# Layer-0 attention: normalisation moved into the 512-token slabs, and the later heads sent through the front/tail pipe

## The chip, the cores and the metric

The kernel runs as one program on the 8 cores of one Trainium2 chip. Core i computes sample i of the batch and no core talks to another. The metric is the device time in microseconds (us) of the slowest core.

## The reference, cut to what matters

Two layers, each an attention part and a feed-forward part on the layer-normed input, joined as `x = x + attention * silu(ffn)`. The change lies in the attention of layer 0:

```python
xn = _layernorm(x, axis=-1)
q = (xn @ Wq.T + bq)   # the same for k and v; 16 heads of 64
scores = jnp.einsum('bhqd,bhkd->bhqk', q, k) / math.sqrt(hd)
scores = jnp.where(causal, scores, -jnp.inf)
attn = jax.nn.softmax(scores, axis=-1)
out = jnp.einsum('bhqk,bhkd->bqhd', attn, v)
s = out.reshape(b, s, d) @ Wo.T + bo
x = x + s * g          # g comes from the feed-forward part
```

One core has 2048 tokens of 1024 features.

## The kernel before, in words

The program is four phases with a barrier between them: `phase_l0f` (feed-forward of layer 0), `phase_l0a` (its attention), `phase_l1f` and `phase_l1a` (layer 1). Only `phase_l0a` is touched. It does this:

1. It loads four weight matrices in eight pieces each (line 476) and casts them to bf16 on ACT (ScalarE, L477).
2. **Normalisation.** For all 16 tiles of 128 tokens, one after the other, it loads `x` into one of two buffers `xwork` (tile `l0a_xw`), normalises (`emit_ln`, L187 to L212: a square with a running sum on ACT that writes its unneeded output to `swork`, tile `l0a_sw`; then small steps on DVE, VectorE, and a cast to `x_bf`), transposes eight 128x128 blocks on PE (TensorE, L298) and copies them into `xn_fm` on ACT (L305). `xn_fm` holds all 2048 tokens.
3. **Four slabs** (`t4`, 512 tokens each). A slab makes projections for q and k (8 chunks each, 8 matmuls a chunk on PE at L314, bias on DVE at L506) and v (L520), then goes through 4 query tiles `qt` times 16 heads, then through the output projection of its four token tiles (bias L732, times the gate L737, plus `x` L740, store of `x1` from `swork`).

A head has two closures made by `mk()`. The **front** multiplies q by k into PSUM (PE, L314), takes the row maximum (DVE), and exponentiates (ACT) into the probability buffer `Pb` (tile `l0a_p`). For `qt` under 8 all keys fit one PSUM tile. From `qt` 8 on the front has a first part of 1024 keys (L589 maximum, L592, L595 exponential) and a second one with the rest and the diagonal block (L606 to L626, L630, L636, L641). The **tail** merges the two sums (L664, L667 on ACT, L670 to L679), scales `Pb` (L682, L686), transposes it on PE (L298) through PSUM into `PT` (ACT, L305), multiplies by v (PE, L314, output `l0a_pspr`), and copies the 64x128 result into `a_col` (ACT, L708). `a_col` is the same memory as `q_col` (tile `l0a_qcol`): a head's output overwrites its own queries.

`Pipe` (depth 1) sets the order in which the closures are written: `push` writes the front of head h+1 and then the tail of head h. Before the change, heads of `qt` under 8 are pushed, with `par = h % 2` choosing a half of `Pb` and of `PT`; heads from `qt` 8 on flush the pipe and write front and tail one after the other, always into the first 2048 columns.

All instructions go through `Em.op`, which puts each on its engine's list in the order written; an engine works its list in order. `Em.op` also works out the semaphore waits. It knows a slice only as one interval of element numbers:

```python
lo = int(ap.offset)
for step, cnt in list(ap.ap):
    span += abs(int(step)) * (int(cnt) - 1)
hi = lo + span + 1
```

The partition step is a row's length, so a slice over all 128 partitions reaches from its first column in partition 0 to its last column in partition 127. Two such slices of one tile overlap by this count whatever their columns are: the two halves of `Pb`, of `PT`, of `sdm` and of `mrow` (the row statistics of a head) count as one place. The queries of even heads lie in partitions 0 to 63 and those of odd heads in 64 to 127, and these two are apart. PSUM tiles count whole.

DMAs are issued by SP (SyncE), also in the order written (L126; the waits are on L143).

Of the kernel before, what the change touches and what calls it, by code (L numbers as in the profile page):

```python
# [9 lines left out]
BF16 = mybir.dt.bfloat16  # L10
AF = mybir.ActivationFunctionType
ALU = mybir.AluOpType
# [3 lines left out]
T = 2048  # L16
D = 1024
NT = T // 128
# [156 lines left out]
P = 128  # L175
# [259 lines left out]
def phase_l0a(nc, em, es, dd, C):  # L435
# [10 lines left out]
    borep = sb("borep", [P, D])  # L446
    xn_fm = sb("xnfm", [P, 8 * T], BF16)
    k_fm = sb("kfm", [P, 8 * T], BF16)
    v_tm = sb("vtm", [P, 16 * 1024], BF16)
    q_col = sb("qcol", [P, 8 * 512], BF16)  # L450
    a_col = q_col
    Pb = sb("p", [P, 2048], BF16)
    PT = sb("pt", [P, 2048], BF16)
    sdm = sb("sdm", [P, 256])
# [28 lines left out]

    for tt in range(NT):
        stg = xwork[tt % 2]
        em.dma("sp", stg, dd["x"][tt * 128:(tt + 1) * 128, :], tag=f"xa{tt}")
        emit_ln(em, stg, x_bf[:], lns, si=tt)
        dst3 = xn_fm[:, :].rearrange("p (c n) -> p c n", c=8)[:, :, tt * 128:(tt + 1) * 128]
        emit_tp8(em, x_bf[:], ps_tp[tt % 2], dst3, ident)

    scale = 1.0 / 8.0
    for t4 in range(4):
        tl = t4 * 512
        for c in range(8):
            for which, wsb, dstcol in [(0, wq_sb, q_col), (1, wk_sb, k_fm)]:
                ps = ps_pr[c % 2]
                emit_mm(em, ps[:],
                        [(wsb[:, d * D + c * 128:d * D + (c + 1) * 128],
                          xn_fm[:, d * T + tl:d * T + tl + 512]) for d in range(8)],
                        tag=f"prj{which}.{t4}.{c}")  # L500
# [9 lines left out]
        for ts4 in range(4):  # L510
            tt = t4 * 4 + ts4
            for half in range(2):
                ps = ps_pr[half]
                emit_mm(em, ps[:],
                        [(xn_fm[:, d * T + tt * 128:d * T + (tt + 1) * 128],
                          wv_sb[:, d * D + half * 512:d * D + half * 512 + 512])
# [8 lines left out]
        for qq in range(4):  # L525
            qt = t4 * 4 + qq
            kpre = qt * 128
            for h in range(H):
                def mk(h=h, qt=qt, qq=qq, kpre=kpre):
# [20 lines left out]
                    def front():  # L550
# [37 lines left out]
                        else:  # L588
# [6 lines left out]
                            em.op("act", lambda e: e.activation(  # L595
                                out=Pb[:, 0:1024], in_=ps_s0[:], func=AF.Exp,
                                scale=scale, bias=mb, accum_out=z_A),
                                ins=[ps_s0[:], mb], outs=[Pb[:, 0:1024], z_A])
                            for lo in range(0, b_len, 512):
# [29 lines left out]
                            if b_len:  # L629
                                em.op("act", lambda e: e.activation(  # L630
                                    out=Pb[:, 1024:1024 + b_len],
                                    in_=ps_s1[:, 0:b_len], func=AF.Exp,
                                    scale=scale, bias=mb, accum_out=z_d),
                                    ins=[ps_s1[:], mb],
                                    outs=[Pb[:, 1024:1024 + b_len], z_d])
# [5 lines left out]
                            em.op("act", lambda e: e.activation(  # L641
                                out=Pb[:, kpre:kpre + 128], in_=sdmh, func=AF.Exp,
                                scale=scale, bias=mb, accum_out=z_d),
                                ins=[sdmh, mb], outs=[Pb[:, kpre:kpre + 128], z_d])

                    def tail():
# [16 lines left out]
                        else:  # L663
# [18 lines left out]
                            em.op("dve", lambda e: e.tensor_scalar(  # L682
                                out=Pb[:, 0:1024], in0=Pb[:, 0:1024], scalar1=alz,
                                scalar2=None, op0=ALU.mult),
                                ins=[Pb[:, 0:1024], alz], outs=[Pb[:, 0:1024]])
                            em.op("dve", lambda e: e.tensor_scalar(  # L686
                                out=Pb[:, 1024:kpre + 128],
                                in0=Pb[:, 1024:kpre + 128], scalar1=zr,
                                scalar2=None, op0=ALU.mult),
                                ins=[Pb[:, 1024:kpre + 128], zr],  # L690
                                outs=[Pb[:, 1024:kpre + 128]])
                        nblk = qt + 1
# [764 lines left out]
```

How the kernel before makes its waits and increments, by code:

```python
            def body(e):  # L140
                for it in self.items[stream]:
                    if it[0] == "w":
                        e.wait_ge(sems[it[1]], it[2])
                    else:
                        _, fn, dom, inc, tag = it
                        instr = fn(e)
                        instr.then_inc(sems[dom], inc)
```

## Time and profile before

| | us |
|---|---|
| median of 2 runs | 11452.45 |
| the two runs | 11418.08 and 11486.82 |
| the profiled execution | 11414.11 |
| span of its slowest core, first to last instruction | 11412.6 |
| layer-0 attention in it, first load of a weight to last store (about) | 3858 to 7459 |
| busy in the whole span: DVE / PE / ACT | 4480 / 3968 / 2159 |

The profile is of one execution on one core. Times in a timeline count from the start of the span. An instruction's idle time in brackets is that of its engine just before it, with the instruction that ended it.

### The profile page before, as it was taken

To read this page: it belongs to the slowest core of one execution; us is meant where nothing else is said; L and a number is where in the kernel's file an instruction comes from. 1 tells how busy PE (TensorE), PEld (TensorE's weight loads), DVE (VectorE), ACT (ScalarE), POOL (GpSimd) and SP (SyncE) were. 2 spreads that over 40 slices of the span, in tenths; PEclk is the share of its full clock that TensorE was granted. 3 is DMA by queue.
4 is the path that set the end of the run, shared out by engine and by line. 5 is a ranking of instruction groups with operands and counts; after the bars stand their busy time and mean duration, and the time that the engine had idled before them with its cause. 6 is when DMAs were issued, how large, how long until landed. Compare 5 with 4: busy or idle time off the path is not lost.

```text
span 11412.6 us, 84655 instructions; the slowest of 8 cores (11393.0 to 11412.6 us)
## 1 busy us (share of the span) xinstructions
PE 3968.4 (35%) x19680; PEld 1935.2 (17%) x19680; DVE 4480.4 (39%) x11136; ACT 2159.3 (19%) x4476; POOL 335.5 (3%) x416
## 2 busy tenths in 40 slices
PE   0000001333333222324222433339644454444544
PEld 0000000111111011112111222227411111111111
DVE  7777766444444232223333333321033333333332
ACT  1111111111111222121222223311211111111111
POOL 0000000000000000000000000000001001011011
PEclk9999999666666555656555655569855555655655
DMA  0000000000000200000000000030200000000000
GB/s 25 26 24 23 24 18 13 4 6 4 4 6 4 79 21 4 18 0 23 1 0 1 23 1 1 1 114 20 84 15 1 30 1 1 30 1 1 30 1 19
DMA packets 54654, 199.26 MB, mean 17 GB/s; under 512 B 5888, under 2 KB 6176, under 8 KB 54176
## 3 DMA queue, kind: packets, MB, share of 16 engines
q1 hardware_dynamic: 54176, 193.85, 5.1%
q8 instruction: 182, 2.98, 0.1%
q14 instruction: 296, 2.42, 0.1%
HBM read 160.27 MB, written 33.55 MB: 17 GB/s over the span
## 4 chain that ended last, share of the span: by engine, by line
DVE 36%; PE 30%; issue 13%; ACT 13%; DMA 3%; DVEq 2%; POOL 2%; ACTq 0%; SPq 0%; POOLq 0%
DVE l0f_qb L263 6%; DVE l0f_qb L269 6%; PE l1a_psm L314 5%; PE l0a_pspr L314 4%; PE l0f_psab L314 3%; PE l0f_psdn L314 3%; ACT l0a_pt L305 3%; PE l0a_pss L314 2%; PE l0a_pstp L298 2%; PE l1a_pso L314 2%; DVEq L143 2%; DVE l0f_qb L285 2%; DVE l0f_qam L242 1%; PE l1f_psg L314 1%; PE l1f_psu L314 1%
## 5 line engine op out<-in xcount | busy, mean ns | idle before, releaser
L298 PE MATMUL l0f_pstp<-cstb_sb,l0f_scrb 128*128 128x128 bf16 x1008 | 136.1, 305 | 2956.1 <-DVE l0f_scrb L290 2956.1
L298 PE MATMUL l0a_pstp<-cstb_sb,l0a_p 128*128 128x128 bf16 x2176 | 272.7, 307 | 1705.7 <-DVE l0a_p L686 1140.9
L263 DVE TENSOR_SCALAR l0f_qb<-l0f_qy 128x512 bf16<-128x512 f32 (+1 forms) x1848 | 694.8, 412 | 300.7 <-ACT l0f_qy L257 215.2
L269 DVE TENSOR_TENSOR l0f_qb<-l0f_qb 128x512 bf16<-128x512 bf16 (+1 forms) x1584 | 652.9, 412 | 140.1 <-DVE l0f_qb L263 3.0
L298 PEld LDWEIGHTS l0f_pstp<-cstb_sb,l0f_scrb 128*128 128x128 bf16 x1008 | 93.4, 134 | 3016.9 <-issue 3016.9
L298 PEld LDWEIGHTS l0a_pstp<-cstb_sb,l0a_p 128*128 128x128 bf16 x2176 | 213.2, 139 | 1752.8 <-issue 1752.8
L589 DVE TENSOR_REDUCE l0a_mrow<-l0a_pss 128x1 f32<-128x1024 f32 x128 | 156.8, 1225 | 770.2 <-PE l0a_pss L314 769.9
L305 ACT ACTIVATE l0a_pt<-l0a_pstp 128x1024 bf16<-128x1024 bf16 (+7 forms) x384 | 297.7, 775 | 726.2 <-PE l0a_pstp L298 706.8
L257 ACT ACTIVATE l0f_qy<-l0f_qz 128x512 f32<-128x512 f32 (+1 forms) x264 | 161.3, 611 | 1344.3 <-DVE l0f_qz L253 1344.3
L413 DVE TENSOR_TENSOR l0f_scrf<-l0f_scrf,l0f_psab 128x512 f32<-128x512 f32 x96 | 61.8, 644 | 838.7 <-PE l0f_psab L314 830.5
L314 PE MATMUL l0a_pspr<-l0a_pt,l0a_vtm 128*64 128x128 bf16 x2176 | 277.7, 310 | 319.9 <-ACT l0a_pt L305 319.9
L314 PE MATMUL l0a_pss<-l0a_kfm,l0a_qcol 64*128 64x512 bf16 (+3 forms) x832 | 341.7, 443 | 131.8 <-ACT l0a_qcol L708 64.9
L314 PE MATMUL l0f_psdn<-l0f_wdq,l0f_scrb 128*128 128x512 bf16 x704 | 314.8, 624 | 87.6 <-ACT l0f_scrb L305 87.6
L314 PEld LDWEIGHTS l0a_pspr<-l0a_pt,l0a_vtm 128*64 128x64 bf16 x2176 | 224.5, 168 | 379.3 <-issue 379.3
L1165 PE MATMUL l1a_pstp<-cstb_sb,l1a_pw 128*128 128x128 bf16 x512 | 74.9, 301 | 580.4 <-POOL l1a_pw L1157 580.4
L801 DVE TENSOR_TENSOR l1f_h3fm<-l1f_sg,l1f_psu 128x256 bf16<-128x256 f32 x192 | 80.9, 421 | 410.3 <-PE l1f_psu L314 403.8
L595 ACT ACTIVATE l0a_p<-l0a_pss,l0a_mrow 128x1024 bf16<-128x1024 f32 x128 | 142.7, 1115 | 502.2 <-DVE l0a_mrow L592 499.3
L558 DVE TENSOR_TENSOR l0a_sdm<-l0a_pss,cstf_sb 128x128 f32<-128x128 f32 x128 | 37.4, 292 | 500.9 <-PE l0a_pss L314 497.2
L314 PE MATMUL l0f_psab<-l0f_wgq,l0f_xqfm 128*128 128x512 bf16 (+1 forms) x768 | 222.6, 444 | 1.3 <-ACT l0f_xqfm L305 1.3
L1152 DVE TENSOR_REDUCE l1a_mrow<-l1a_pw 128x2 f32<-128x512 bf16 x128 | 87.8, 686 | 331.2 <-ACT l1a_pw L1148 331.2
L993 DVE TENSOR_SCALAR l1a_tphi<-l1a_psm,cstf_sb 128x512 bf16<-128x512 f32 (+1 forms) x128 | 95.3, 745 | 283.1 <-PE l1a_psm L314 271.4
L314 PE MATMUL l1f_psg<-l1f_xnfm,l1f_wg 128*128 128x256 bf16 x1536 | 199.9, 273 | 1.4 <-ACT l1f_xnfm L305 1.4
(244 smaller groups left out, 8478.9 us busy)
## 6 DMA issues: line engine op xcount, KB each, us to landing
l0a_xw<-x SPq DMA_DIRECT2D x32, 512.0 KB, 4.8
l1a_xw<-x SPq DMA_DIRECT2D x32, 512.0 KB, 4.8
l0f_scrf<-wg SPq DMA_DIRECT2D x22, 512.0 KB, 4.1
l0f_scrf<-wu SPq DMA_DIRECT2D x22, 512.0 KB, 4.1
l0f_scrf<-wd SPq DMA_DIRECT2D x16, 512.0 KB, 3.9
l0f_scrf<-x SPq DMA_DIRECT2D x16, 512.0 KB, 3.8
g<-l0f_scrf SPq DMA_DIRECT2D x16, 512.0 KB, 2.6
l0a_gw<-g SPq DMA_DIRECT2D x16, 512.0 KB, 4.3
```

Of the source, the lines that this page charges most:

```text
L143: e.wait_ge(sems[it[1]], it[2])
L242: em.op("dve", lambda e: e.tensor_reduce(out=amax, in_=src3, axis=AX.X, op=ALU.max, apply_absolute_value=True), ins=[src], outs=[amax])
L257: em.op("act", lambda e: e.activation(out=y, in_=z, func=AF.Abs), ins=[z], outs=[y])
L263: em.op(eng, lambda e: e.tensor_scalar(out=dstb, in0=y, scalar1=MID[j], scalar2=WJ[j], op0=ALU.is_gt, op1=ALU.mult), ins=[y], outs=[dstb])
L269: em.op(eng, lambda e: e.tensor_tensor(out=dstb, in0=a, in1=bb, op=ALU.add), ins=[a, bb], outs=[dstb])
L285: em.op("dve", lambda e: e.tensor_tensor(out=b1.rearrange("p (f b) -> p f b", b=16), in0=b0.rearrange("p (f b) -> p f b", b=16), in1=scale ...
L298: last = e.transpose(ps_tp[:, j * 128:(j + 1) * 128], in_=src_bf[:, j * 128:(j + 1) * 128], identity=ident)
L305: if evac != "act" else e.activation(out=dst3, in_=src3, func=AF.Copy),
L314: last = e.matmul(ps_ap, lhsT=l, rhs=r, start=(start and i == 0), stop=(stop and i == n - 1))
L589: em.op("dve", lambda e: e.tensor_reduce(out=m_A, in_=sA[:, 0:1024], axis=AX.X, op=ALU.max), ins=[sA[:]], outs=[m_A])
L595: em.op("act", lambda e: e.activation(out=Pb[:, 0:1024], in_=ps_s0[:], func=AF.Exp, scale=scale, bias=mb, accum_out=z_A), ins=[ps_s0[:], m ...
L993: e.tensor_scalar(out=tph, in0=ps_m0[0:w, :], scalar1=sqap, scalar2=None, op0=ALU.mult),
```

## The change

Three things. The normalisation of a slab's four tiles is written at the head of that slab, and `xn_fm` shrinks from 2048 to 512 columns a chunk, so that each slab overwrites it. `Pb` and `PT` grow from 2048 to 4096 columns, with a half of 2048 for even and for odd heads at every `qt`. Heads from `qt` 8 on are pushed through the pipe like the others. No instruction is added or taken away.

```diff
-    xn_fm = sb("xnfm", [P, 8 * T], BF16)
+    xn_fm = sb("xnfm", [P, 8 * 512], BF16)
...
-    Pb = sb("p", [P, 2048], BF16)
-    PT = sb("pt", [P, 2048], BF16)
+    Pb = sb("p", [P, 4096], BF16)
+    PT = sb("pt", [P, 4096], BF16)
...
-    for tt in range(NT):
-        stg = xwork[tt % 2]
-        em.dma("sp", stg, dd["x"][tt * 128:(tt + 1) * 128, :], tag=f"xa{tt}")
-        emit_ln(em, stg, x_bf[:], lns, si=tt)
-        dst3 = xn_fm[:, :].rearrange("p (c n) -> p c n", c=8)[:, :, tt * 128:(tt + 1) * 128]
-        emit_tp8(em, x_bf[:], ps_tp[tt % 2], dst3, ident)
...
     for t4 in range(4):
         tl = t4 * 512
+        for loc in range(4):
+            tt = t4 * 4 + loc
+            stg = xwork[tt % 2]
+            em.dma("sp", stg, dd["x"][tt * 128:(tt + 1) * 128, :], tag=f"xa{tt}")
+            emit_ln(em, stg, x_bf[:], lns, si=tt)
+            dst3 = xn_fm[:, :].rearrange("p (c n) -> p c n", c=8)[:, :, loc * 128:(loc + 1) * 128]
+            emit_tp8(em, x_bf[:], ps_tp[tt % 2], dst3, ident)
...
-                    if qt < 8:
-                        sA = (ps_s0, ps_s1)[par]
-                        pb0 = par * 1024
-                    else:
-                        sA = ps_s0
-                        pb0 = 0
+                    sA = (ps_s0, ps_s1)[par] if qt < 8 else ps_s0
+                    pb0 = par * 2048
...
-                                out=Pb[:, 0:1024], in_=ps_s0[:], func=AF.Exp,
+                                out=Pb[:, pb0:pb0 + 1024], in_=ps_s0[:], func=AF.Exp,
...
-                fr, tl = mk()
-                if qt < 8:
-                    apipe.push(fr, tl)
-                else:
-                    apipe.flush()
-                    fr()
-                    tl()
+                apipe.push(*mk())
```

The other `Pb` slices of the second branch get `pb0` in the same way. Line numbers after the change are up to 12 lower.

PE's list in the middle of `qt` 9, before: from the last product with v of one head (`l0a_pspr1`) through the next head. `l0a_pss` are the scores, `l0a_pstp` the transposes; a bracket names the engines whose semaphores a row waits for.

```order
L314 MATMUL l0a_pspr1<-l0a_pt,l0a_vtm 64x128 x9
L314 MATMUL l0a_pss0<-l0a_kfm,l0a_qcol 128x512
L314 MATMUL l0a_pss0<-l0a_kfm,l0a_qcol 128x512 [waits pe]
L314 MATMUL l0a_pss1<-l0a_kfm,l0a_qcol 128x128
L314 MATMUL l0a_pss1<-l0a_kfm,l0a_qcol 128x128 [waits pe]
L298 MATMUL l0a_pstp0<-cstb_sb,l0a_p 128x128 [waits dve]
```

PE's list at the same place after the change:

```order
L314 MATMUL l0a_pspr1<-l0a_pt,l0a_vtm 64x128 x9
L314 MATMUL l0a_pss0<-l0a_kfm,l0a_qcol 128x512 [waits act]
L314 MATMUL l0a_pss0<-l0a_kfm,l0a_qcol 128x512 [waits pe]
L314 MATMUL l0a_pss1<-l0a_kfm,l0a_qcol 128x128
L314 MATMUL l0a_pss1<-l0a_kfm,l0a_qcol 128x128 [waits pe]
L298 MATMUL l0a_pstp0<-cstb_sb,l0a_p 128x128 [waits act,dve]
```

The rows stand in the same order, but they belong to other heads: before, scores and transposes are of one head; after, the scores are of head h+2, behind the product with v of head h, and the transposes that follow are of head h+1. The first score row now waits for an ACT instruction (the copy into `a_col` of head h), and the first transpose waits for an ACT instruction too (the last exponential of the front ahead of it).

SP's list where the first slab ends (`l0a_gw` is the load of the gate, `l0a_xw<-x` a load of `x`, `x<-l0a_sw` the store of `x1`), the difference from before to after:

```order
 L126 DMA l0a_xw<-x 128x1024
 L126 DMA x<-l0a_sw 128x1024
+L126 DMA l0a_xw<-x 128x1024 x4
 L126 DMA l0a_gw<-g 128x1024
 L126 DMA l0a_xw<-x 128x1024
```

Four loads of `x` now stand behind the slab's last store and ahead of the next slab's first load of the gate; the same happens at two more places.

PE's list where slab 2 ends (`qt` 11, 12 blocks a head) and slab 3 begins, the difference:

```order
 L298 MATMUL l0a_pstp<-cstb_sb,l0a_p 128x128 x12
 L314 MATMUL l0a_pspr<-l0a_pt,l0a_vtm 64x128 x12
-L314 MATMUL l0a_pss<-l0a_kfm,l0a_qcol 128x512 x2
-L314 MATMUL l0a_pss<-l0a_kfm,l0a_qcol 128x384
-L314 MATMUL l0a_pss<-l0a_kfm,l0a_qcol 128x128
 L298 MATMUL l0a_pstp<-cstb_sb,l0a_p 128x128 x12
 L314 MATMUL l0a_pspr<-l0a_pt,l0a_vtm 64x128 x12
 L314 MATMUL l0a_pspr<-l0a_wo,l0a_qcol 128x512 x64
+L298 MATMUL l0a_pstp<-cstb_sb,l0a_xbf 128x128 x32
 L314 MATMUL l0a_pspr<-l0a_xnfm,l0a_wq 128x512 x8
```

The last two tails of a slab now follow each other without scores between them, and the 32 transposes of the next slab's normalisation stand between the output projection and the next projection of q.

## Rows read from the trace of the kernel before

**Rows 1.** Cores: span and mean granted TensorE clock (1 is 2.4 GHz).

```profile
core 5: 11412.6 us, clock 0.665
```

**Rows 2.** A stretch of slab 2: length, busy PE, PEld, DVE, ACT, POOL, clock, DMA.

```profile
5345.00:6215.00 870.00, 242.73 (x1475) 145.01 (x1475) 270.73 (x929) 241.95 (x568) 1.57 (x16) 0.50 0.00 0
```

**Rows 3.** Timeline, one head of query tile 9 (front, tail) and the next score.

```profile
5613.16 1.25 PE L314 MATMUL l0a_pspr<-l0a_pt,l0a_vtm 128*64 128x128 bf16 x10 [1.58 <-ACT l0a_pt L305]
...
5614.34 1.85 PE L314 MATMUL l0a_pss<-l0a_kfm,l0a_qcol 64*128 64x512 bf16 x4
5614.50 0.27 ACT L708 ACTIVATE l0a_qcol<-l0a_pspr 64x128 bf16<-64x128 f32 x1 [1.49 <-PE l0a_pspr L314]
...
5615.78 1.23 DVE L589 TENSOR_REDUCE l0a_mrow<-l0a_pss 128x1 f32<-128x1024 f32 x1 [5.58 <-PE l0a_pss L314]
...
5621.04 0.15 DVE L636 COPY l0a_mrow<-l0a_mrow 128x1 f32<-128x1 f32 x1 [0.78 <-ACT l0a_p L630]
...
5621.95 0.16 DVE L664 TENSOR_TENSOR l0a_mrow<-l0a_mrow 128x1 f32<-128x1 f32 x1 [0.76 <-ACT l0a_p L641]
...
5624.79 1.22 PE L298 MATMUL l0a_pstp<-cstb_sb,l0a_p 128*128 128x128 bf16 x10 [8.60 <-DVE l0a_p L686]
...
5628.77 1.85 PE L314 MATMUL l0a_pss<-l0a_kfm,l0a_qcol 64*128 64x512 bf16 x4
```

**Rows 4.** Timeline, a tail and the next front of query tile 7, in the pipe.

```profile
5123.40 0.16 DVE L650 TENSOR_TENSOR l0a_mrow<-l0a_mrow 128x1 f32<-128x1 f32 x1 [2.01 <-ACT l0a_p L583]
...
5126.85 1.03 PE L314 MATMUL l0a_pspr<-l0a_pt,l0a_vtm 128*64 128x128 bf16 x8 [1.26 <-ACT l0a_pt L305]
5127.98 0.27 ACT L708 ACTIVATE l0a_qcol<-l0a_pspr 64x128 bf16<-64x128 f32 x1 [1.27 <-PE l0a_pspr L314]
...
5128.39 1.20 PE L314 MATMUL l0a_pss<-l0a_kfm,l0a_qcol 64*128 64x512 bf16 x2 [0.51 <-ACT l0a_qcol L708]
...
5134.32 0.16 DVE L650 TENSOR_TENSOR l0a_mrow<-l0a_mrow 128x1 f32<-128x1 f32 x1 [2.01 <-ACT l0a_p L583]
```

**Rows 5.** Line L708: who waited for it (us in total, times).

```profile
PE l0a_pss L314: 64.9, 124
```

**Rows 6.** Tile l0a_xw: the squares of the normalisation (ns, first and last start).

```profile
L187 ACT ACTIVATE l0a_sw<-l0a_xw x16: 1048/1049/1057, 3948.2 to 4068.6; 128x1024 f32<-128x1024 f32 x16
```

**Rows 7.** Timeline of PE: first q group of slabs 0 to 3, and some second k groups.

```profile
4076.94 3.57 PE L314 MATMUL l0a_pspr<-l0a_xnfm,l0a_wq 128*128 128x512 bf16 x8 [1.27 <-ACT l0a_xnfm L305]
...
4088.61 1.89 PE L314 MATMUL l0a_pspr<-l0a_xnfm,l0a_wk 128*128 128x512 bf16 x8 [1.12 <-DVE l0a_qcol L506]
...
4581.77 3.25 PE L314 MATMUL l0a_pspr<-l0a_xnfm,l0a_wq 128*128 128x512 bf16 x8 [3.06 <-DVE l0a_sw L732]
...
5291.46 1.89 PE L314 MATMUL l0a_pspr<-l0a_xnfm,l0a_wq 128*128 128x512 bf16 x8 [2.22 <-DVE l0a_sw L732]
...
5300.92 1.89 PE L314 MATMUL l0a_pspr<-l0a_xnfm,l0a_wk 128*128 128x512 bf16 x8 [1.12 <-DVE l0a_qcol L506]
...
6305.33 1.89 PE L314 MATMUL l0a_pspr<-l0a_xnfm,l0a_wq 128*128 128x512 bf16 x8 [2.17 <-DVE l0a_sw L732]
```

**Rows 8.** Timeline of DVE: the last L740 of slabs 0 to 2.

```profile
4584.99 1.22 DVE L740 TENSOR_TENSOR l0a_sw<-l0a_gw,l0a_xw 128x1024 f32<-128x1024 f32 x1 [0.17 <-DVE l0a_gw L737]
...
5293.96 1.22 DVE L740 TENSOR_TENSOR l0a_sw<-l0a_gw,l0a_xw 128x1024 f32<-128x1024 f32 x1 [0.17 <-DVE l0a_gw L737]
...
6307.52 1.23 DVE L740 TENSOR_TENSOR l0a_sw<-l0a_gw,l0a_xw 128x1024 f32<-128x1024 f32 x1 [0.17 <-DVE l0a_gw L737]
```

**Rows 9.** Timeline of SP at the end of slab 1: store, then the next load.

```profile
5295.27 0.32 SPq L126 DMA_DIRECT2D x<-l0a_sw  x1
5295.68 0.38 SPq L126 DMA_DIRECT2D l0a_gw<-g  x1
```

**Rows 10.** DMAs from 5262 to 5300 (median to landing), and all into l0a_xw.

```profile
l0a_gw<-g SPq DMA_DIRECT2D x4, 512.0 KB, 4.2
...
DMA to landing us min/median/max: 3.2/4.2/7.4
```

More of the change, by code:

```diff
@@ L498, in phase_l0a @@
                         [(wsb[:, d * D + c * 128:d * D + (c + 1) * 128],
-                          xn_fm[:, d * T + tl:d * T + tl + 512]) for d in range(8)],
+                          xn_fm[:, d * 512:d * 512 + 512]) for d in range(8)],
                         tag=f"prj{which}.{t4}.{c}")
@@ L514, in phase_l0a @@
                 emit_mm(em, ps[:],
-                        [(xn_fm[:, d * T + tt * 128:d * T + (tt + 1) * 128],
+                        [(xn_fm[:, d * 512 + ts4 * 128:d * 512 + (ts4 + 1) * 128],
                           wv_sb[:, d * D + half * 512:d * D + half * 512 + 512])
@@ L595, in front @@
                             em.op("act", lambda e: e.activation(
-                                out=Pb[:, 0:1024], in_=ps_s0[:], func=AF.Exp,
+                                out=Pb[:, pb0:pb0 + 1024], in_=ps_s0[:], func=AF.Exp,
                                 scale=scale, bias=mb, accum_out=z_A),
-                                ins=[ps_s0[:], mb], outs=[Pb[:, 0:1024], z_A])
+                                ins=[ps_s0[:], mb],
+                                outs=[Pb[:, pb0:pb0 + 1024], z_A])
                             for lo in range(0, b_len, 512):
@@ L630, in front @@
                                 em.op("act", lambda e: e.activation(
-                                    out=Pb[:, 1024:1024 + b_len],
+                                    out=Pb[:, pb0 + 1024:pb0 + 1024 + b_len],
                                     in_=ps_s1[:, 0:b_len], func=AF.Exp,
@@ L634, in front @@
                                     ins=[ps_s1[:], mb],
-                                    outs=[Pb[:, 1024:1024 + b_len], z_d])
+                                    outs=[Pb[:, pb0 + 1024:pb0 + 1024 + b_len], z_d])
                                 em.op("dve", lambda e: e.tensor_copy(
@@ L641, in front @@
                             em.op("act", lambda e: e.activation(
-                                out=Pb[:, kpre:kpre + 128], in_=sdmh, func=AF.Exp,
-                                scale=scale, bias=mb, accum_out=z_d),
-                                ins=[sdmh, mb], outs=[Pb[:, kpre:kpre + 128], z_d])
+                                out=Pb[:, pb0 + kpre:pb0 + kpre + 128], in_=sdmh,
+                                func=AF.Exp, scale=scale, bias=mb, accum_out=z_d),
+                                ins=[sdmh, mb],
+                                outs=[Pb[:, pb0 + kpre:pb0 + kpre + 128], z_d])
                     def tail():
@@ L682, in tail @@
                             em.op("dve", lambda e: e.tensor_scalar(
-                                out=Pb[:, 0:1024], in0=Pb[:, 0:1024], scalar1=alz,
-                                scalar2=None, op0=ALU.mult),
[L685 to L691, printed above, removed]
+                                out=Pb[:, pb0:pb0 + 1024], in0=Pb[:, pb0:pb0 + 1024],
+                                scalar1=alz, scalar2=None, op0=ALU.mult),
+                                ins=[Pb[:, pb0:pb0 + 1024], alz],
+                                outs=[Pb[:, pb0:pb0 + 1024]])
+                            em.op("dve", lambda e: e.tensor_scalar(
+                                out=Pb[:, pb0 + 1024:pb0 + kpre + 128],
+                                in0=Pb[:, pb0 + 1024:pb0 + kpre + 128], scalar1=zr,
+                                scalar2=None, op0=ALU.mult),
+                                ins=[Pb[:, pb0 + 1024:pb0 + kpre + 128], zr],
+                                outs=[Pb[:, pb0 + 1024:pb0 + kpre + 128]])
                         nblk = qt + 1
```

## The prediction

> **What bounds the kernel now.** First the cores: the slowest one spans 11412.6 us at a mean clock of 0.665 [rows 1]. The profiled execution took 11414.1 us, so 1.5 us lie outside the span. It stands 4 us under the faster of the two timed runs (11418) and 0.3% under their median (11452). I sum against 11414.1.
>
> Then a stretch of the second half of the attention, with no projections in it: in 870 us PE is busy for 243, DVE for 271, ACT for 242, and the clock is the lower level, 0.50, or 1.2 GHz [rows 2]. No engine is near full. Such a stage is a chain of waits, and only what shortens or lengthens the chain counts.
>
> Then the timeline of one head [rows 3]. The reader should see that every row begins as the one before it ends. Scores at 5614.34, maximum at 5615.78, merge of the sums at 5621.95, transposes at 5624.79, next scores at 5628.77: a head takes 14.43 us. I call the piece from scores to merge the front (F = 5621.95 - 5614.34 = 7.61) and the rest the tail (T = 6.82). One thing is not in the chain: the copy L708 into `a_col`. The next scores start at 5614.34, 0.16 us before L708 at 5614.50, because the next head's queries lie in the other 64 partitions.
>
> Last, a head of query tile 7, which is already in the pipe [rows 4]. If the pipe overlapped anything, the tail's first DVE step L650 would run while the next front works. It doesn't: DVE stood idle for 2.01 us before L650 until ACT's L583, the last exponential of the next front. And PE stood idle for 0.51 us before the scores until L708. A head takes 5134.32 - 5123.40 = 10.92 us, and again it is one chain. The cause is in the code: all `mrow` slices count as overlapping, so the tail of head h waits for the statistics written by the front of h+1; and the scores of h+2 read the partitions that L708 of h writes.
>
> **The change, part by part.** *Heads from query tile 8 on go through the pipe.* There are 128, 64 in each of slabs 2 and 3. No instruction is added, so the question is whether front and tail run side by side. By the wait rule they can't. The merge of head h (after: L662) touches `mrow`, hence waits for ACT's last exponential (after: L638) of front h+1. The first score matmul of h+2 waits for L708 of h. Between these two waits each step feeds the next, as in [rows 3]. So the chain of a slab is a front, a front, then tail and front in turn, all in sequence. The larger `Pb` and `PT` free nothing, since their halves count as overlapping too, and that was not the wait that held.
>
> What changes is the join from tail to front. Before, scores start 0.16 us before L708 starts. In the pipe they start 5128.39 - 5127.98 = 0.41 us after it starts [rows 4]. The difference is 0.57 us a head; the waits in the heads that are already piped say the same (64.9 us over 124 times, 0.52 each [rows 5], plus the 0.07 by which scores now begin before the product with v ends: 5613.16 + 1.25 against 5614.34). Behind the waiting score matmul stand, on PE, the next scores and transposes; DVE and ACT wait for these, so all of it is paid. Each slab has 62 such joins: 2 x 62 x 0.57 = 70.7 us.
>
> The wait's cost is not in the trace for these heads, so its bounds: at least L708's own 0.27 us [rows 4] (33 us in all); at most twice the 0.41 plus the 0.16, 0.98 us (122 us), if the wait for ACT that the transposes also gain has its own price. I take 0.57, measured between the same instructions.
>
> The page "Perfetto Trace Analysis" of the Trainium skill (Per-instruction lifecycle) says that the profiled window of an ACT instruction leaves out the semaphore's way to its readers. By durations alone the added piece would be the 0.27 us of L708 and the sum 33 us; by starts it is 0.57 and 71. The trace agrees with the page: 0.14 us lie between L708's end (5128.25) and the scores (5128.39) [rows 4].
>
> Given back once a slab: the second front follows the first with no tail between. Its scores (1.44 us up to the maximum [rows 3]) are hidden, and in slab 3 its maximum stands right behind the first head's L636 in DVE's list and need not wait for the last exponential (5621.95 - 5621.19, the end of L636, = 0.76 us). That is 1.4 + 2.2 = 3.6 us. The last two tails save nothing: the second one's ACT step stands behind the first one's L708 in ACT's list. Net +67.1 us, bounds 30 and 118.
>
> *The normalisation moves.* Up front it is a chain too: a tile takes (4068.6 - 3948.2) / 15 = 8.03 us [rows 6], and from the last square to the first q matmul 4076.94 - 4068.6 = 8.3 [rows 6, 7]. Twelve tiles leave the start: -12 x 8.03 = -96.4 us.
>
> They come back between the slabs. On SP the loads of `x` stand behind the slab's last store, which waits for the last L740; so they can't begin before it ends. From there: 0.50 us to the issue (L740 ends at 5295.18; the issue in that place of the queue, now a gate load, is at 5295.68 [rows 8, 9]), 4.2 us to landing for that place [rows 10], three tiles of 8.03, and 8.3 from the last square to the projection: 37.1 us. The square also writes `swork`, which the store reads, but that store was issued earlier. Before, the projection ran ahead of this point, since PE only waited for L732: it started at 4581.77, 5291.46 and 6305.33, against L740 ends (start plus duration [rows 8]) of 4586.21, 5295.18 and 6308.75, so 4.4, 3.7 and 3.4 us before [rows 7, 8]. The shifts are 41.5, 40.8 and 40.5, together 122.8 us.
>
> After a stage of transposes the projection starts at the lower clock: in slab 0 its first group of 8 matmuls takes 3.57 us, in slab 2, straight after the output projection, 1.89. From first q group to second k group that is 4088.61 - 4076.94 = 11.67 against 5300.92 - 5291.46 = 9.46 [rows 7], 2.2 us more. Slab 1 began slow already (3.25). Two slabs pay: +4.4.
>
> Sum of this part: 122.8 + 4.4 - 96.4 = +30.8 us. Landing between 3.2 and 7.4 [rows 10] instead of 4.2 makes 27.8 to 40.4. The loads of gate and `x` for the next output projection move behind the four `x` loads, but are needed hundreds of us later, behind 64 heads. The other three phases are untouched.
>
> **Sum.** 11414.1 + 67.1 + 30.8 = 11512 us. Ends: 11414.1 + 30 + 27.8 = 11472, and 11414.1 + 118 + 40.4 = 11572.
>
> **The rivals.** *A: the pipe does overlap.* If the tail of h hid wholly beside the front of h+1, a head would take 7.61 instead of 14.43 us: 126 x 6.82 = 859 us less, with the normalisation's 30.8 some 10586 us. For it: engines under a third busy [rows 2], and each head now has its own half of `Pb` and `PT`. Against it: heads that have had both all along sit in one chain [rows 4].
>
> The Trainium skill speaks for A: "Perfetto Trace Analysis" (Optimization Strategy) says that the same gap repeating over a stretch can mean that there are too few buffers for the next tile. By that the second half of the buffers should close the gap, with A's time. The trace of the piped heads disagrees: two buffers, and 2.01 us of idle time before L650 all the same.
>
> *B: the normalisation of the next slab runs beside the output projection,* DVE and ACT having room there. It could hide at most its four tiles, 32 us three times: 11512 - 96 = 11416, no slower than before. Against it: SP's order, with the loads behind the store that waits for the last L740 [rows 9].
>
> *C: slower by more than I say, because the clock doesn't come back.* If PE, cold after the transposes, stayed at 1.2 GHz through a whole projection, each of its 24 groups of 8 matmuls in slabs 1 to 3 would cost 3.57 - 1.89 = 1.68 us more: 3 x 24 x 1.68 = 121 us, or 11633 in place of 11512, 1.9% over the profiled execution. It decides only if the slow groups go on past the third. Against it: slab 0 has just this history, and its fourth group takes 1.89 [rows 7]. Together with the upper end of the wait it passes 2%.
>
> **How the numbers follow.** The chain forecast gets 0.90, A 0.02, B 0.04, C 0.04. The predicted time is 11512 us. The ends of the sum are 11472 and 11572; the two runs of before lie 0.6% apart, so I widen to 11470 and 11585 us, which leaves out the rivals and some of the tails. About 2% is what a measurement of this kernel can tell from no change, and +0.9% is inside it. Faster by over 2% is A: 0.02. Slower by over 2% needs C with the upper bounds: 0.04. Within 2%: 0.94.
>
> **What would show it.** Right: heads of query tile 9 about 15.0 us apart (L707 to L707); an idle time near 0.5 us before the scores, released by L707; the tail's L662 released by L638; DVE, ACT and PE each still under a third busy; about 37 us from the last L733 of a slab to its next q group; the first q group at 4076.94 - 96.4 = 3980.5. Wrong: heads under 13 us apart, L662 starting before L638 of the next head, squares of a slab starting before the last L733, or groups of 3.57 us beyond the third in a projection.

## The result, and the profile after

The changed kernel takes 11573.8 us (median of 11 executions, 11514.5 to 11646.2). The kernel before, on the same chip, takes 11421.4 (10 executions, 11412.1 to 11540.9). The ratio is 1.011, with a 95% interval of 1.0069 to 1.0152. The forecast was 11512, no change within 2%, slightly on the slow side; the measured time lies in its range, near the upper end.

The cores first. In the profiled execution after, core 3 spans 11642.1 us, core 0 some 96 less.

```profile
core 0: 11545.9 us, clock 0.656
...
core 3: 11642.1 us, clock 0.654
```

So the span of core 3 must not be set against [rows 1] as a whole. One plain fact is needed to read it: in some executions a part of the cores goes through the dense matmuls of the layer-1 feed-forward at a granted clock of 0.81. Here is a stretch of 500 us on core 3 and then on core 0 of the same die (columns as in [rows 2], with the DMA rate in GB/s at the end):

```profile
7801.00:8301.00 500.00, 495.17 (x3093) 335.62 (x3092) 63.59 (x151) 74.81 (x179) 0.00 (x0) 0.81 0.04 16
...
7801.00:8301.00 500.00, 491.56 (x3741) 365.17 (x3739) 78.55 (x187) 90.56 (x218) 0.00 (x0) 1.00 0.05 18
```

In the profile of before the same matmuls ran from 7653.4 to 8140.3 at 273 ns each (median), here on core 3 from 7755.0 to 8341.6 at 306 ns. That is 100 us in code that the change doesn't touch. The change itself is read from the attention of layer 0, from the first square of the normalisation to the end of the last addition of `x`: 3948.2 to 7459.0 before, 3950.9 to 7560.8 after, or 3510.8 against 3609.9 us. **On these two cores the attention is 99.1 us longer; 97.9 were forecast.**

The stretch that answers to [rows 2], in slab 2 of the kernel after: the same clock, and each engine a little less busy.

```profile
5422.00:6291.00 869.00, 237.86 (x1427) 140.58 (x1428) 260.95 (x895) 234.80 (x551) 0.88 (x9) 0.50 0.00 0
```

Then the timeline of a head of query tile 9, which answers to [rows 3]. The first four rows belong to a tail's end and a front's start, L662 and the rest to the tail of the head before that front.

```profile
5591.64 0.27 ACT L707 ACTIVATE l0a_qcol<-l0a_pspr 64x128 bf16<-64x128 f32 x1 [1.48 <-PE l0a_pspr L314]
...
5592.05 1.83 PE L314 MATMUL l0a_pss<-l0a_kfm,l0a_qcol 64*128 64x512 bf16 x4 [0.51 <-ACT l0a_qcol L707]
...
5593.47 1.23 DVE L585 TENSOR_REDUCE l0a_mrow<-l0a_pss 128x1 f32<-128x1024 f32 x1 [6.13 <-PE l0a_pss L314]
...
5598.97 0.40 ACT L638 ACTIVATE l0a_p<-l0a_sdm,l0a_mrow 128x128 bf16<-128x128 f32 x1 [0.42 <-DVE l0a_mrow L633]
...
5599.64 0.16 DVE L662 TENSOR_TENSOR l0a_mrow<-l0a_mrow 128x1 f32<-128x1 f32 x1 [0.76 <-ACT l0a_p L638]
...
5602.46 1.22 PE L298 MATMUL l0a_pstp<-cstb_sb,l0a_p 128*128 128x128 bf16 x10 [8.58 <-DVE l0a_p L685]
...
5605.27 1.25 PE L314 MATMUL l0a_pspr<-l0a_pt,l0a_vtm 128*64 128x128 bf16 x10 [1.58 <-ACT l0a_pt L305]
5606.61 0.27 ACT L707 ACTIVATE l0a_qcol<-l0a_pspr 64x128 bf16<-64x128 f32 x1 [1.49 <-PE l0a_pspr L314]
```

From copy to copy a head takes 14.97 us, where it took 14.43. The tail's L662 starts when the next front's last exponential is done, and the scores start 0.41 us after the copy L707, with 0.51 us of idle time that the copy ended. Who waits for the copy in all, to set against [rows 5]:

```profile
L707 ACT ACTIVATE l0a_qcol<-l0a_pspr x256: 269/270/271, 4046.4 to 7528.0; 64x128 bf16<-64x128 f32 x128
...
  PE l0a_pss L314: 130.0, 248
```

The number of waits doubled, from 124 to 248, and so did their sum.

Next, the join between slabs 0 and 1, a timeline of DVE, SP, ACT and PE. It answers to [rows 6 to 9].

```profile
4487.42 1.23 DVE L733 TENSOR_TENSOR l0a_sw<-l0a_gw,l0a_xw 128x1024 f32<-128x1024 f32 x1 [0.17 <-DVE l0a_gw L730]
...
4489.20 19.17 SPq L126 DMA_DIRECT2D l0a_xw<-x  x4
...
4493.31 1.06 ACT L187 ACTIVATE l0a_sw<-l0a_xw 128x1024 f32<-128x1024 f32 x1 [37.62 <-DMA l0a_xw<-x]
...
4497.03 1.28 ACT L205 ACT_TABLE_LOAD   x1 [2.57 <-DVE l0a_small L202]
...
4502.28 1.05 ACT L187 ACTIVATE l0a_sw<-l0a_xw 128x1024 f32<-128x1024 f32 x1
...
4526.27 3.57 PE L314 MATMUL l0a_pspr<-l0a_xnfm,l0a_wq 128*128 128x512 bf16 x8 [1.26 <-ACT l0a_xnfm L305]
...
4584.39 1.28 ACT L574 ACT_TABLE_LOAD   x1 [58.26 <-DVE l0a_mrow L565]
```

The last addition ends at 4488.65. The load is issued 0.55 us later, the first square follows after another 4.1, and the first q group comes 37.6 us after the addition (38.0 and 38.6 at the other joins; 37.1 were forecast). Two rows are new, and the forecast didn't have them: an ACT_TABLE_LOAD before the first square root (L205) and another before the first exponential of the slab. The source has no more instructions than before, as the section on the change says. But the program on the chip has: ACT's function table is exchanged each time the kernel goes from exponentials to square roots and back. Before, that was 2 loads in this phase, now 8.

Setting the starts of the same instructions against each other in both profiles gives the sum term by term (us; "last v" is the last L520 of a slab):

| part | forecast | measured |
|---|---|---|
| twelve tiles leave the start: first square to first q, 128.7 to 33.0 | -96.4 | -95.8 |
| three joins: start of the slab's last addition to the next q, from -3.2, -2.5, -2.2 to 38.9, 39.2, 39.8 | +122.8 | +125.8 |
| projections: first q to last v, four slabs | +4.4 | -1.3 |
| heads of slabs 0 and 1: last v to last copy | 0 | +0.4, +1.0 |
| heads of slabs 2 and 3: 931.8 to 966.5 and 1068.0 to 1103.0 | +67.1 | +34.7, +35.0 |
| output projections: last copy to last addition | 0 | -0.7 |
| sum | +97.9 | +99.1 |

This sets one core of each kernel against the other, the slowest of its profile. Over the eight cores of this profile and of a second one of each kernel (the last experiment), the medians of the attention are 3503.4 and 3505.0 us before, 3615.2 and 3611.2 after: 106 to 112 us longer. First tiles, joins and heads agree with the table within 1 us. The projections and output projections are what differs: 217.0 and 218.2 to 222.7 and 219.9 us, and 123.6 and 126.2 to 125.9 and 127.3. Their lines in the table, -1.3 and -0.7, are within what cores and executions of one kernel differ by.

### The profile page after: what moved, and what is told of

Same layout as the page of the kernel before. It is cut to its first block, busy times and chain, and to the rows that moved or that the text cites. A ratio compares the mean times of both kernels' runs of the same rounds, so it can differ in the third digit from the quotient of the medians.

```text
span 11642.1 us, 84907 instructions; the slowest of 8 cores (11545.9 to 11642.1 us)
## 1 busy us (share of the span) xinstructions
PE 4108.1 (35%) x19680; PEld 1983.7 (17%) x19680; DVE 4477.6 (38%) x11136; ACT 2166.0 (19%) x4482; POOL 335.4 (3%) x416
## 4 chain that ended last, share of the span: by engine, by line
DVE 36%; PE 30%; issue 13%; ACT 13%; DMA 3%; DVEq 2%; POOL 2%; SPq 1%; ACTq 0%; POOLq 0%
DVE l0f_qb L263 6%; DVE l0f_qb L269 6%; PE l1a_psm L314 5%; PE l0a_pspr L314 4%; PE l0f_psab L314 3%; PE l0f_psdn L314 3%; ACT l0a_pt L305 3%; PE l0a_pss L314 2%; PE l1a_pso L314 2%; PE l0a_pstp L298 2%; DVEq L143 2%; PE l1f_psg L314 2%; PE l1f_psdn L314 2%; PE l1f_psu L314 2%; DVE l0f_qb L285 2%
## 5 line engine op out<-in xcount | busy, mean ns | idle before, releaser
L314 PE MATMUL l1f_psg<-l1f_xnfm,l1f_wg 128*128 128x256 bf16 x1536 | 236.4, 306 | 1.4 <-ACT l1f_xnfm L305 1.4
L314 PE MATMUL l1f_psu<-l1f_xnfm,l1f_wu 128*128 128x256 bf16 x1536 | 235.9, 306 | 0.0
```

The costliest lines, as they stand in the source:

```text
L314: last = e.matmul(ps_ap, lhsT=l, rhs=r, start=(start and i == 0), stop=(stop and i == n - 1))
```

## The experiments

**One part alone: the normalisation moved, the later heads as before.**

```diff
-                apipe.push(*mk())
+                fr, tl_ = mk()
+                if qt < 8:
+                    apipe.push(fr, tl_)
+                else:
+                    apipe.flush()
+                    fr()
+                    tl_()
```

> The changed kernel with the old order of heads from query tile 8 on (front and tail of a head one after the other, no pipe); the normalisation stays inside the slabs. Chain theory: the two parts of the change add up. A head of query tile 9 is back at 14.43 us (14.98 in the changed kernel); the attention of layer 0, from the first square to the last addition, falls from the 3609.9 us of the changed kernel by about 67 to about 3543, which is 32 over the 3510.8 of the kernel before; a whole run about 32 us over the kernel before, ratio 1.003. Rival (the normalisation in the slabs is the whole cost, the pipe costs nothing): the attention stays near 3610, ratio near 1.009. Second rival (the pipe is the whole cost): 3511, ratio 1.000.

Measured: 11509.0 us, ratio 1.003 (1.0008 to 1.0052). The attention took 3549.9 us and query tile 9 was back at 14.43 us a head. The heads of slab 2 in its timeline, last v and last copy:

```profile
5340.35 0.69 DVE L520 TENSOR_TENSOR l0a_vtm<-l0a_pspr,l0a_bvrep 128x512 bf16<-128x512 f32 x1 [1.04 <-PE l0a_pspr L314]
...
6272.62 0.27 ACT L707 ACTIVATE l0a_qcol<-l0a_pspr 64x128 bf16<-64x128 f32 x1 [1.70 <-PE l0a_pspr L314]
```

That is 932.3 us, and 1069.9 in slab 3, against 966.5 and 1103.0 with the pipe. So the pipe alone costs 34.2 + 33.1 = 67.3 us in the heads; 67.1 were forecast. The attention here is 39.1 us over that of before, where the forecast of the moved normalisation was 30.8. (The attentions as a whole differ by 60.0, not 67.3: the output projections and projections of this profile, which no edit touches, took some 7 us longer. Over the eight cores of this execution the attention takes 3547 to 3566 us.)

**The price of the join: the head's output in a tile of its own.** If the added 0.55 us is the wait for the copy into the queries' memory, it must go when the copy writes elsewhere.

```diff
-    a_col = q_col
+    a_col = sb("acol", [P, 8 * 512], BF16)
```

> The changed kernel with a tile of its own for the heads' outputs, so that a_col is no longer the memory of q_col and the scores of head h+2 need not wait for the copy of head h. Chain theory: every join from tail to front is 0.57 us shorter, in the 62 joins of all four slabs: query tile 9 at 14.98 - 0.57 = 14.41 us a head, query tile 7 at 10.91 - 0.57 = 10.34; the attention 3609.9 - 248 x 0.57 = 3469 us; a whole run about 11373, ratio 0.996. Rival (the longer heads have another cause, such as the order of the heads or the larger buffers): query tile 9 stays at 14.98, query tile 7 at 10.91, ratio 1.009.

Measured: 11458.8 us, ratio 0.9991 (0.9966 to 1.0016); the attention 3472.3 us. The timeline of query tile 9:

```profile
5570.58 1.85 PE L314 MATMUL l0a_pss<-l0a_kfm,l0a_qcol 64*128 64x512 bf16 x4
5570.74 0.27 ACT L707 ACTIVATE l0a_acol<-l0a_pspr 64x128 bf16<-64x128 f32 x1 [1.49 <-PE l0a_pspr L314]
...
5577.53 0.40 ACT L638 ACTIVATE l0a_p<-l0a_sdm,l0a_mrow 128x128 bf16<-128x128 f32 x1 [0.42 <-DVE l0a_mrow L633]
...
5578.19 0.16 DVE L662 TENSOR_TENSOR l0a_mrow<-l0a_mrow 128x1 f32<-128x1 f32 x1 [0.76 <-ACT l0a_p L638]
```

The scores again start 0.16 us before the copy, a head takes 14.43 us, and the gain is the same in every slab (34 to 36 us), the heads of query tile 7 included (10.35). This is the added cost, shown. In slabs 2 and 3 it only buys back what the pipe cost: the chain, seen at L638 and L662, is untouched. (The whole time shows less of the gain than the attention: 0.996 was expected, just outside the interval. In this profile cores 2, 3, 6 and 7 take 542 to 577 us for the dense stage of layer 1, where the others take 488; the last experiment has more on this.) The slices that count as one place were the named cause of it, so they come next.

**The cause the forecast named: overlapping slices.** On top of the last edit, each parity gets tiles of its own for probabilities, diagonal block and row statistics, so that no false overlap between these is left. `PT` stays one tile.

```diff
-    Pb = sb("p", [P, 4096], BF16)
+    Pbs = [sb("p%d" % i, [P, 2048], BF16) for i in range(2)]
-    sdm = sb("sdm", [P, 256])
+    sdms = [sb("sdm%d" % i, [P, 128]) for i in range(2)]
-    mrow = sb("mrow", [P, 16])
+    mrows = [sb("mrow%d" % i, [P, 8]) for i in range(2)]
```

> As e3_own_output, and the row statistics, the diagonal scores and the probabilities of even and odd heads are tiles of their own, so that the wait rule sees them apart. Theory 1 (two locks: the wait rule, and the written order): with the first lock gone little is won at the later heads, since on PE the scores of head h+2 still stand behind the product with v of head h, and on DVE the tail of h behind the whole front of h+1; a head of query tile 9 loses only about 0.3 us against e3 (the merge need not wait for the last exponential, but its ACT step still stands behind it), to about 14.1; a head of query tile 7 loses 1.9 us, to about 8.5; the attention about 3469 - 38 - 190 = 3240 us, a whole run about 11145, ratio 0.976. Theory 2 (the wait rule alone holds the pipe back): front and tail overlap, a head of query tile 9 takes about 8 us, the attention falls below 2700 us, ratio below 0.93.

Measured: 11199.1 us, ratio 0.9731 (0.9672 to 0.9791); the attention 3184.2 us. Query tile 7 fell from 10.35 to 8.25 us a head, but query tile 9 only from 14.43 to 13.90. Its timeline shows what holds it now.

```profile
5342.30 0.60 PE L314 MATMUL l0a_pss<-l0a_kfm,l0a_qcol 64*128 64x512 bf16 x1
...
5343.74 1.22 DVE L587 TENSOR_REDUCE l0a_mrow<-l0a_pss 128x1 f32<-128x1024 f32 x1 [5.57 <-PE l0a_pss L314]
...
5349.06 0.15 DVE L664 TENSOR_TENSOR l0a_mrow<-l0a_mrow 128x1 f32<-128x1 f32 x1
5349.24 0.40 ACT L640 ACTIVATE l0a_p<-l0a_sdm,l0a_mrow 128x128 bf16<-128x128 f32 x1 [0.42 <-DVE l0a_mrow L664]
...
5350.00 0.22 DVE L670 SCALAR_TENSOR_TENSOR l0a_mrow<-l0a_mrow 128x1 f32<-128x1 f32 x1 [0.79 <-ACT l0a_mrow L667]
...
5352.20 1.23 PE L298 MATMUL l0a_pstp<-cstb_sb,l0a_p 128*128 128x128 bf16 x10 [8.05 <-DVE l0a_p L687]
...
5355.01 1.24 PE L314 MATMUL l0a_pspr<-l0a_pt,l0a_vtm 128*64 128x128 bf16 x10 [1.58 <-ACT l0a_pt L305]
5356.19 1.33 PE L314 MATMUL l0a_pss<-l0a_kfm,l0a_qcol 64*128 64x512 bf16 x2
```

The tail's first DVE step, here L664, no longer waits for anything: it starts 0.18 us before the next front's last exponential. Still a head gains only half a microsecond, because of where the tail stands: L664 behind the whole front in DVE's list, its step L667 behind that exponential in ACT's, so that L670 waits for it. And DVE is idle for 5.57 us before a front's maximum, since the scores stand in PE's list behind the transposes and the product with v of the tail before, as the last three rows show. So there is a second lock beside the wait rule, the order in which the instructions were written, and without the wait rule that lock alone keeps the later heads in one chain.

**Both locks off: the two heads interleaved on each list.** Tiles as in the last experiment, and a head cut into smaller closures: `qk0`, `qk1` (scores of the first and second part), `f1`, `f2` (maximum and exponentials of the parts; `frontS` where there is only one part), `tA`, `tB` (merge and scaling; `tS`), `tp` (transposes), `pv` (product with v and copy). One copy of a row sum is dropped, the exponential adding straight into its place.

```diff
+        at(0, "qk0")
+        for i in range(-1, n):
+            if t4 < 2:
+                at(i + 2, "qk0")
+                at(i + 1, "frontS")
+                at(i, "tS", "tp", "pv")
+            else:
+                at(i + 1, "qk1")
+                at(i, "tA")
+                at(i + 1, "f1")
+                at(i, "tB", "tp")
+                at(i + 2, "qk0")
+                at(i + 1, "f2")
+                at(i, "pv")
```

> As e4_own_tiles, and the order is written anew: the scores of a later head are issued on PE ahead of the transposes of an earlier one, and from query tile 8 on the DVE steps of a tail stand between the two parts of the next front; a copy of a sum (L633) is dropped, the exponential adds into its place directly. The same results are computed. Theory 1 (two locks, the written order is the second): front and tail now run side by side; a head of query tile 9 falls to 8 to 9.5 us, one of query tile 7 to 5 to 7, the attention to between 2100 and 2700 us, a whole run 10000 to 10600, ratio 0.87 to 0.93. Rival (the engines or the PSUM tiles bound a head near its present time): query tile 9 stays over 12 us, ratio over 0.96.

Measured: 9970.7 us, ratio 0.8691 (0.8654 to 0.8728), below the expected range. The attention took 1994.7 us. A head of query tile 9 takes 7.52 us, one of query tile 7 4.84. A stretch of slab 2 (columns as in [rows 2]):

```profile
4720.00:5200.00 480.00, 260.98 (x1533) 155.01 (x1533) 266.77 (x926) 244.73 (x597) 1.57 (x16) 0.50 0.00 1
```

The work per microsecond has nearly doubled: DVE is busy for 56% instead of 31, PE for 54 instead of 28, at the same clock of 0.50. The page's line of the scores (busy, mean ns of one, then idle time and what ended most of it) names no wait for the copy, which took 64.9 us before the change [rows 5] and is gone since the output has a tile of its own:

```profile
L314 PE MATMUL l0a_pss<-l0a_kfm,l0a_qcol 64*128 64x512 bf16 (+3 forms) x832 | 367.5, 443 | 82.2 <-PE l0a_pss L314 9.5
```

**Which lock is the greater: the new order, with the tiles shared as before.** The closures and their order as in the last experiment, but `a_col` is `q_col` again, and there is one `Pb`, one `sdm` and one `mrow`.

```diff
-    a_col = sb("acol", [P, 8 * 512], BF16)
-    Pbs = [sb("p%d" % i, [P, 2048], BF16) for i in range(2)]
+    a_col = q_col
+    Pb = sb("p", [P, 4096], BF16)
...
-    mrows = [sb("mrow%d" % i, [P, 8]) for i in range(2)]
+    mrow = sb("mrow", [P, 16])
```

> The written order of e5_interleaved, but with the shared tiles of the changed kernel: a_col in q_col's memory, one tile each for probabilities, diagonal scores and row statistics, so that the wait rule again counts even and odd heads as one place. Theory (both locks must go): the interleaved lists don't help while the wait rule stands; front and tail of neighbouring heads wait for each other at almost every step, a head of query tile 9 stays over 12.5 us and one of query tile 7 over 8, the attention over 3000 us, ratio 0.95 to 1.01. Rival (the written order alone was the lock): near e5, query tile 9 under 9 us, ratio under 0.90.

Measured: 10479.5 us, ratio 0.9132 (0.9081 to 0.9183); the attention 2521.3 us, query tile 9 about 10.0 us a head. **This expectation was a miss**: I had taken the wait rule for the greater lock. The timeline shows both that false waits are left and how much the order does in spite of them.

```profile
5150.29 1.22 DVE L588 TENSOR_REDUCE l0a_mrow<-l0a_pss 128x1 f32<-128x1024 f32 x1 [0.95 <-ACT l0a_mrow L672]
...
5153.25 0.22 DVE L677 SCALAR_TENSOR_TENSOR l0a_mrow<-l0a_mrow 128x1 f32<-128x1 f32 x1 [1.47 <-ACT l0a_p L594]
...
5155.22 0.28 DVE L610 TENSOR_TENSOR l0a_sdm<-l0a_pss,cstf_sb 128x128 f32<-128x128 f32 x1
5155.45 1.23 PE L298 MATMUL l0a_pstp<-cstb_sb,l0a_p 128*128 128x128 bf16 x10 [4.69 <-DVE l0a_p L694]
...
5156.61 1.33 PE L314 MATMUL l0a_pss<-l0a_kfm,l0a_qcol 64*128 64x512 bf16 x2
...
5158.26 1.24 PE L314 MATMUL l0a_pspr<-l0a_pt,l0a_vtm 128*64 128x128 bf16 x10 [0.32 <-ACT l0a_pt L305]
```

The maximum L588 and the merge step L677 wait for an ACT step of the other head (L672, L594), 0.95 and 1.47 us. But the next scores now run between transposes and product with v, where PE would only wait for ACT, and DVE's masking and maxima of one head (L610 on) run beside the other's transposes. For query tile 9 the four combinations are (own tiles: those of the last three edits, `a_col` among them):

| us a head | written order of the change | interleaved order |
|---|---|---|
| shared tiles | 14.98 | 10.0 |
| own tiles | 13.90 | 7.52 |

The order is worth 5.0 us with shared tiles and 6.4 with own ones, the tiles 1.1 and 2.5. (The interleaved column also lacks the dropped copy, 0.15 us on DVE [L636 in rows 3]; it was not tried apart.) In query tile 7 the tiles take a head from 10.91 to 8.25, the order from 10.91 to 6.7, both to 4.84.

**Both kernels again, for the layer-1 part.** No edit.

> The kernel before, unchanged, with a second profile. Question: whether the granted clock of 0.81 in the feed-forward part of layer 1, seen in the profile of the changed kernel, belongs to the change. Theory (it doesn't): here too some cores show about 0.81 there, the matmuls of that part span more than the 487 us of the first profile on such a core, and the mean clock of the cores differs by 0.003 or more between dies or executions. Rival (the change brings it): all cores stay at 0.97 there and 487 us, clocks 0.665 to 0.666 on all cores in all executions.

> The changed kernel, unchanged, on the same chip as the kernel before. Theory: the attention of layer 0 again takes 3610 us (3511 before), and beyond that the time differs only by the clock of the feed-forward part of layer 1; the fastest execution lies about 100 us over the fastest of the kernel before, ratio 1.009. Rival (the change also lengthens later parts): the parts after the attention take more than 20 us longer on cores whose clock there is the same.

Measured: the kernel before 11452.4 us, ratio to itself 0.9975 (0.9941 to 1.001). In its profile, as in the first one, the layer-1 matmuls take 273 ns on all eight cores, so no profile shows the other case for this kernel. In five of its ten executions some cores span 70 to 97 us more than the fastest, at a mean clock of 0.654 to 0.659, as in the kernel after; that this time lies in the same stage is likely, but not shown. The kernel after 11556.0 us, ratio 1.0088 (1.0057 to 1.0119). Its profile has both cases in one execution. The two dies, and the gate matmuls of layer 1 (ns minimum, median, maximum; first and last start) on core 5 of die 1 and then core 2 of die 0:

```profile
die 0 (median of its cores): 11622.5 us, clock 0.654
die 1 (median of its cores): 11513.5 us, clock 0.664
```

```profile
L314 PE MATMUL l1f_psg<-l1f_xnfm,l1f_wg x1536: 272/273/417, 7753.4 to 8240.1; 128*128 128x256 bf16 x192
...
L314 PE MATMUL l1f_psg<-l1f_xnfm,l1f_wg x1536: 272/306/418, 7764.7 to 8347.0; 128*128 128x256 bf16 x192
```

The attention takes 3612.7 us on core 5 and 3607.3 on core 2, the same within 0.2%, while the dense stage takes 487 against 582 us. So the extra time belongs to the clock of some cores there, with the kernel unchanged. On the cores of the kernel after that stay at 273 ns for the whole stage, everything behind the attention takes 3946 to 3955 us, before 3943 to 3954: the change lengthens nothing there. The lowest times of the two kernels, 11410.1 and 11517.4 us here, differ by 107, against the 99 in the attention.

## Why the prediction was right, point by point

**The chain.** Right. Heads 14.98 us apart where about 15.0 were forecast, the idle time before the scores 0.51 us, released by the copy, L662 released by L638, and all three engines under a third busy. Rival A, in which the pipe overlaps (10586 us), didn't happen. Nor did spare buffers close the gap: every head had its half of `Pb` and `PT`, and it stayed. The wait rule counts such halves as one place; with tiles of their own for `Pb` and the statistics a head still takes 13.90 us.

**The join.** 70.7 - 3.6 = 67.1 us were forecast; the heads against those of the kernel with only the normalisation moved give 67.3. The price of 0.57 a head, read from heads that were already in the pipe, was right to 0.02: query tile 9 shows 0.55 (the other piped ones 0.5 to 0.8, averaged over a tile's heads, but for the last tile of a slab). The edit of one line that moves the output takes it away. The other value weighed there, 0.27 us by the copy's own duration, would have given half of it.

**The normalisation.** The step that moved tiles out of the start was right (-96.4 against -95.8). The joins were forecast at +122.8 and measured at +125.8. The sum came out close partly because errors cancel: what the forecast left out on ACT is longer, and its clock term didn't show in the profiled cores.
- "No instruction is added" is wrong for ACT. Six table loads of 1.28 us, a square-root and an exponential one at each of three joins, stand on the path. The exponential one delays the start of a slab's heads by all of it: from the last L520 to the first exponential it is 3.90, 3.75 and 3.75 us in slabs 1 to 3, where it was 2.63, 2.47 and 2.47. The timelines of slab 1, before and then after:

```profile
4637.84 0.69 DVE L520 TENSOR_TENSOR l0a_vtm<-l0a_pspr,l0a_bvrep 128x512 bf16<-128x512 f32 x1 [1.03 <-PE l0a_pspr L314]
4640.47 0.69 ACT L578 ACTIVATE l0a_p<-l0a_pss,l0a_mrow 128x512 bf16<-128x512 f32 x1 [91.58 <-DVE l0a_mrow L569]
...
4581.78 0.69 DVE L520 TENSOR_TENSOR l0a_vtm<-l0a_pspr,l0a_bvrep 128x512 bf16<-128x512 f32 x1 [1.03 <-PE l0a_pspr L314]
4585.68 0.69 ACT L574 ACTIVATE l0a_p<-l0a_pss,l0a_mrow 128x512 bf16<-128x512 f32 x1
```

  The square-root one makes the first tile of a join 8.97 us long, where the forecast took the mean of 8.03. From first square to first q it is 32.96, 33.03 and 33.25 us against 32.4, which is 2.1 of the joins' excess of 3.0. The other 0.9 lies ahead of the first square, which starts 4.66, 4.99 and 5.35 us after the addition ends, against 4.7. The trace of before had both rows of such a load, in other places; the forecast didn't ask what the move repeats. A rule of the Trainium skill says it ("ScalarE: Activation LUTs", Table sets: the hidden batching unit): an exponential followed by a square root needs two loads. The page prices a switch at about 2.7 us with a drain; the trace shows only the 1.28 of the load on the path.
- The clock term, +4.4 us for slow first groups, rests on a reading that the runs don't bear out. The forecast took it that a projection starts slow behind transposes and at full pace behind an output projection. But which groups are slow changes between executions of one kernel. In [rows 7] slab 2 starts at 1.89 us a group; in the second profile of the same kernel, at the same place behind the output projection, it starts like this:

```profile
5294.61 3.57 PE L314 MATMUL l0a_pspr<-l0a_xnfm,l0a_wq 128*128 128x512 bf16 x8 [4.12 <-DVE l0a_sw L732]
5299.38 3.57 PE L314 MATMUL l0a_pspr<-l0a_xnfm,l0a_wk 128*128 128x512 bf16 x8 [1.20 <-DVE l0a_qcol L506]
5302.74 2.35 PE L314 MATMUL l0a_pspr<-l0a_xnfm,l0a_wq 128*128 128x512 bf16 x8
```

  And a slow first group need not cost anything, because of a wait that the forecast overlooked: before, DVE was still busy with the end of the old slab, and the second group waited for DVE. It started 4.73 us after the first in [rows 7] and 4.77 after the slow one above; after the change 4.32. The second group of slab 2 in the first profile of before, then the first two after:

```profile
5296.19 1.89 PE L314 MATMUL l0a_pspr<-l0a_xnfm,l0a_wk 128*128 128x512 bf16 x8 [2.84 <-DVE l0a_qcol L506]
...
5279.60 3.21 PE L314 MATMUL l0a_pspr<-l0a_xnfm,l0a_wq 128*128 128x512 bf16 x8 [1.26 <-ACT l0a_xnfm L305]
5283.92 1.89 PE L314 MATMUL l0a_pspr<-l0a_xnfm,l0a_wk 128*128 128x512 bf16 x8 [1.11 <-DVE l0a_qcol L506]
```

  The size of the term stays open: -1.3 us between the two profiled cores, +5.7 and +1.7 between the medians of eight cores.

Rivals B (normalisation beside the output projection) and C (the clock doesn't come back) didn't happen: no square of a slab starts before its predecessor's last addition, and the projections of slabs 1 to 3 are at 1.89 us by their fourth group at the latest.

**The time.** 11512 was summed against the profiled execution of before. The lowest time after, 11514.5, lies 102 us over the lowest before, and 107 in the second series, where the sum had 98. The median after is 62 us above the forecast, and 11 us inside the range; that is in part luck, since no term of the sum stands for those 62 us. In the one profiled execution, cores at 0.81 in layer 1 are about 100 us longer there, and others reach the attention 31 to 44 us later than core 3 does. Whether the change makes such executions more frequent was not settled: in the first series the medians lie 59 us (after) and 9 us (before) over the lowest, in the second 39 and 42.

**What the forecast had too narrow.** It named one cause of the chain, the wait rule. The runs show two: the rule, and the order in which front and tail are written. The second is the greater here, and was to be seen in the PE rows printed above: the scores of head h+2 stand behind the product with v of head h. The forecast quoted them for the new wait alone. The time came out right because the change left the written order as it was, and in that order the chain stays whatever the tiles are: 13.90 us a head with own tiles, 14.98 with shared ones. By the cause that the forecast named it was luck: with the order interleaved, the wait rule alone would have held a head at 10.0 us.

Not tried: the pipe alone with the normalisation up front (its price here, 67.3 us, is the difference of two kernels); and hiding the normalisation beside the output projection, which by the three joins (37.6, 38.0 and 38.6 us) is an estimate of 114 us at most.

## What to carry to other kernels

A software pipe overlaps only what each engine's list interleaves. Before counting buffers, read one engine's list and ask of each waiting instruction what ready work stands behind it; then give the two iterations tiles of their own, since a tracker that knows a slice as one interval sees halves of a tile as one place. And when a stage is moved into a loop, look on ACT for the functions that it now alternates: each change of table is an instruction that no source line shows.

## What the runs showed of the hardware that was not expected

- A dense stage can run at a granted clock of 0.81 on some cores while others run at full clock in the same execution: 306 against 273 ns a matmul, 582 against 487 us for the stage (cores 2 and 5 of the second profile after). The Trainium skill ("TensorE: Matmul & The Clock Gate", Part 1) names such a third level, 13/16; the trace agrees with the level. The page has a whole die go to it; the first profile after differs, with 0.81 on cores 2 and 3 and 1.00 on cores 0 and 1 of the same die. What decides when it is granted was not tried.
- A table load on ACT takes 1.28 us. It delays the first exponential of a slab by all of it (2.63 to 3.90 us behind the last L520 in slab 1), and the first tile of a join starts its second square 8.97 us after the first (4493.31 to 4502.28), the tiles behind it 7.8 to 8.2.
- With both locks off a head takes 7.52 us, less than the 7.61 from scores to merge in [rows 3], at the lower clock level and with no engine above 56%.
